# The value product of an attention slot split in two, and the side work of the slot moved between its pairs of score products

### What is the reference?

```python
x = x + attention(layernorm(x))            # 16 heads, head size 16, softmax over 512 keys
x = x + cross_attention(layernorm(x), ctx) # softmax(q ctx^T / 16) ctx
x = x + experts(layernorm(x))              # shared part + top 2 of 8 experts
```

### What does the change do?

`values`, `project_qk`, `project_v`, `project_out`, `context_logits` and `router` take a list of halves and do only those; the waits stand ahead of the first half and the signal behind the second. In a slot the first half of the value product (256 of the 512 columns, for the four heads) now stands behind the first pair and the second half behind the third pair. Halves of side work stand behind the second and the fourth pair; the transposes and the small products that are not halved stand behind one of the two. The value product thus has 8 matmuls of 256 columns in place of 4 of 512, with their weights loaded for each half.

```diff
-            def values(b, par, s):
+            def values(b, par, s, halves=range(2)):
 
                 g, kb = divmod(s, TB)
-                pe.wait_ge(exp_done, 64 * b + 4 * s + 4)
-                if s == 0:
-                    pe.wait_ge(v_done, 4 * (b + 1))
-                if kb == 0 and not (isinstance(b, int) and b == 0 and s == 0):
-
-                    pe.wait_ge(o_done, NG * b + g)
-                for j in range(GH):
-                    mm = pe.matmul(bank[6][32 * j:32 * j + 32, :], VO[par][:, kb, g * GH + j, :],
-                                   probs[:, kb % 2, j, :], start=(kb == 0), stop=(kb == TB - 1))
-                mm.then_inc(pv_done, 1)
+                if halves[0] == 0:
+                    pe.wait_ge(exp_done, 64 * b + 4 * s + 4)
+                    if s == 0:
+                        pe.wait_ge(v_done, 4 * (b + 1))
+                    if kb == 0 and not (isinstance(b, int) and b == 0 and s == 0):
+
+                        pe.wait_ge(o_done, NG * b + g)
+                for i in halves:
+                    q = slice(i * HB, (i + 1) * HB)
+                    for j in range(GH):
+                        mm = pe.matmul(bank[6][32 * j:32 * j + 32, q],
+                                       VO[par][:, kb, g * GH + j, :], probs[:, kb % 2, j, q],
+                                       start=(kb == 0 and i == 0),
+                                       stop=(kb == TB - 1 and i == 1))
+                if halves[-1] == 1:
+                    mm.then_inc(pv_done, 1)
...
                     for j in range(GH):
                         scores(b, par, s, j)
                         next(ahead, None)
-                        if j == 1:
+                        if j in (0, 2):
                             if s > 0:
-                                values(b, par, s - 1)
+                                values(b, par, s - 1, [j // 2])
                             elif prv:
-                                values(b - 1, 1 - par, SLOTS - 1)
-                            if prv2 and s == 10:
-                                in_end = count_rows(b - 2, in_end)
-                        if j == 2:
-                            if isinstance(b, int) and b == 0 and s < 4:
-                                in_mid = project_qk(1, s, in_mid)
-                            if prv2 and s in (2, 3):
-                                in_mid = front_transposes(b - 2, 1, s - 2, in_mid)
-                            if prv2 and s == 4:
-                                in_mid = router(b - 2, in_mid)
-                            if nxt and s in (5, 6):
-                                in_mid = project_v(b + 1, s - 5, in_mid)
-                            if nxt2 and s in (7, 8):
-                                in_mid = transposes(b + 2, s - 7, in_mid)
-                            if nxt2 and 9 <= s < 13:
-                                in_mid = project_qk(b + 2, s - 9, in_mid)
-                            if prv and s == 13:
-                                in_mid = context_logits(b - 1, in_mid)
-                            if prv and s == 14:
-                                in_mid = turn_probs(b - 1, in_mid)
-                            if prv and s == 15:
-                                in_mid = context_values(b - 1, 0, in_mid)
+                                values(b - 1, 1 - par, SLOTS - 1, [j // 2])
+                            continue
+                        if j == 1 and prv2 and s == 10:
+                            in_end = count_rows(b - 2, in_end)
+                        part = [j // 2]
+                        if isinstance(b, int) and b == 0 and s < 4:
+                            in_mid = project_qk(1, s, in_mid, part)
+                        if prv2 and s in (2, 3) and j == 1:
+                            in_mid = front_transposes(b - 2, 1, s - 2, in_mid)
+                        if prv2 and s == 4:
+                            in_mid = router(b - 2, in_mid, part)
+                        if nxt and s in (5, 6):
+                            in_mid = project_v(b + 1, s - 5, in_mid, part)
+                        if nxt2 and s in (7, 8) and j == 1:
+                            in_mid = transposes(b + 2, s - 7, in_mid)
+                        if nxt2 and 9 <= s < 13:
+                            in_mid = project_qk(b + 2, s - 9, in_mid, part)
+                        if prv and s == 13:
+                            in_mid = context_logits(b - 1, in_mid, part)
+                        if prv and s == 14 and j == 1:
+                            in_mid = turn_probs(b - 1, in_mid)
+                        if prv and s == 15 and j == 1:
+                            in_mid = context_values(b - 1, 0, in_mid)
+                        if prv and s == 15 and j == 3:
+                            in_end = context_values(b - 1, 1, in_end)
+                        if prv and s in (7, 8):
+                            in_end = project_out(b - 1, s - 7, in_end, part)
+                        if prv and s in (11, 12) and j == 3:
+                            in_end = front_transposes(b - 1, 0, s - 11, in_end)
...
-                    if prv and s in (7, 8):
-                        in_end = project_out(b - 1, s - 7, in_end)
-                    if prv and s in (11, 12):
-                        in_end = front_transposes(b - 1, 0, s - 11, in_end)
-                    if prv and s == 15:
-                        in_end = context_values(b - 1, 1, in_end)
...
```

The other functions are halved in the same way, `project_qk` by its two steps of the contraction and the others by their output tiles:

```diff
-            def project_qk(a, i, prev):
-                pe.wait_ge(xnT_done, KD * (a + 1))
-                misc_free(prev)
+            def project_qk(a, i, prev, ks=range(KD)):
+                if ks[0] == 0:
+                    pe.wait_ge(xnT_done, KD * (a + 1))
+                    misc_free(prev)
                 c = CHUNKS[i]
-                for k in range(KD):
+                for k in ks:
                     mm = pe.matmul(projected(a, i)[:], wqk[:, k, c * P:(c + 1) * P],
                                    xnT[0][:, k, :],
                                    start=(k == 0), stop=(k == KD - 1))
+                if ks[-1] < KD - 1:
+                    return prev
                 mm.then_inc(qkmm_done, 1)
                 return qk_done, 4 * a + i + 1
```

More of the change, by code:

```diff
@@ L605, in project_qk, with project_v @@
                                    start=(k == 0), stop=(k == KD - 1))
+                if ks[-1] < KD - 1:
+                    return prev
                 mm.then_inc(qkmm_done, 1)
                 return qk_done, 4 * a + i + 1
-            def project_v(a, i, prev):
-                misc_free(prev)
-                for t in range(2):
+            def project_v(a, i, prev, ts=range(2)):
+                if ts[0] == 0:
+                    misc_free(prev)
+                for t in ts:
                     for k in range(KD):
@@ L615, in project_v @@
                                        wv[:, k, :], start=(k == 0), stop=(k == KD - 1))
+                if ts[-1] < 1:
+                    return prev
                 mm.then_inc(vmm_done, 1)
@@ L657, in turn_heads, with project_out @@
                 return oT_done, KD * b + k + 1
[L659 to L662, removed]
+            def project_out(b, i, prev, ts=range(2)):
+                if ts[0] == 0:
+                    pe.wait_ge(oT_done, KD * (b + 1))
+                    misc_free(prev)
+                for t in ts:
                     for k in range(KD):
@@ L708, in front_transposes, with context_logits @@
                 return f_T, KD * (2 * a + r) + k + 1
[L710 to L715, removed]
+            def context_logits(a, prev, halves=range(2)):
+                if halves[0] == 0:
+                    pe.wait_ge(f_T, KD * (2 * a + 1))
+                    pe.wait_ge(ctx_in, 32 * (a + 1))
+                    misc_free(prev)
+                for t in range(2 * halves[0], 2 * halves[-1] + 2):
                     for k in range(KD):
@@ L719, in context_logits @@
                                        start=(k == 0), stop=(k == KD - 1))
+                if halves[-1] < 1:
+                    return prev
                 mm.then_inc(lg_done, 1)
@@ L740, in context_values, with router @@
                 return x2_done, TB * a + 2 * i + 2
[L742 to L745, removed]
+            def router(a, prev, halves=range(2)):
+                if halves[0] == 0:
+                    pe.wait_ge(f_T, KD * (2 * a + 2))
+                    misc_free(prev)
+                for t in range(2 * halves[0], 2 * halves[-1] + 2):
                     for k in range(KD):
```

### Where does the old version spend its time?

How to read it: one execution, slowest core, us unless ns; L and a number is a source line. 1 busy time by engine, 2 the same in 40 slices (tenths; PEclk the granted TensorE clock), 3 DMA queues, 4 the chain that set the end, 5 groups by cost and what they waited for, 6 DMA issues and landing times. The chain is left out here.

```text
span 942.5 us, 17671 instructions
## 1 busy us (share of the span) xinstructions
PE 855.8 (91%) x5232; PEld 514.9 (55%) x5232; DVE 656.9 (70%) x1551; ACT 592.9 (63%) x1259; POOL 320.9 (34%) x325
## 2 busy tenths in 40 slices
PE   4599999989999999998999999999984898999987
PEld 2223324435444543543544444336884898999987
DVE  3677678777868778878787787784683565666365
ACT  2236676666677567666666657787761676777654
POOL 1103221220264146226326403316275444455410
PEclk9669999999999999999999999999997999999999
DMA  3734942133135223314513613304423555454892
GB/s 115 166 61 110 201 117 74 40 96 69 44 113 100 50 79 102 96 51 131 79 44 119 132 47 98 123 2 140 135 74 85 146 170 164 137 147 125 230 231 95
DMA packets 103938, 102.15 MB, mean 108 GB/s; under 512 B 26646, under 2 KB 97558, under 8 KB 103574
## 3 DMA queue, kind: packets, MB, share of 16 engines
q1 hardware_dynamic: 91046, 78.93, 32.8%
q0 software_dynamic: 12800, 22.10, 8.4%
HBM read 59.68 MB, written 41.24 MB: 107 GB/s over the span
## 5 line engine op out<-in xcount | busy, mean ns | idle before, releaser
L1421 DVE TENSOR_REDUCE mneg<-bank 128x1 f32<-128x512 f32 x512 | 335.8, 683 | 112.1 <-PE bank L628 110.4
L1133 ACT ACTIVATE probs<-bank 128x512 f32<-128x512 f32 x512 | 284.2, 602 | 193.1 <-PE bank L683 191.6
L628 PE MATMUL bank<-KS,QS 96*128 96x512 bf16 x512 | 201.9, 396 | 25.8 <-DVE mneg L1421 15.2
L683 PE MATMUL bank<-QS,KS 98*128 98x512 bf16 x512 | 195.4, 384 | 2.3 <-ACT probs L1133 1.7
L696 PE MATMUL bank<-probs,VO 128*32 128x512 f32 x1024 | 136.4, 604 | 7.2 <-ACT o_sb L1079 6.7
L683 PEld LDWEIGHTS bank<-QS,KS 98*128 98x128 bf16 x512 | 50.5, 99 | 138.3 <-ACT probs L1133 74.6
L628 PEld LDWEIGHTS bank<-KS,QS 96*128 96x128 bf16 x512 | 50.1, 98 | 116.0 <-DVE mneg L1421 79.3
L2037 POOL DMA_INDIRECT y_rows<-yt,mt x72 | 69.0, 959 | 81.5 <-ACT yt L1317 81.2
L1970 POOL DMA_INDIRECT x_rows<-xn,rows_i x64 | 65.2, 1019 | 45.7 <-DVE rows_i L1629 27.7
L860 PE MATMUL bank<-w,xT 128*128 x432 | 71.9, 304 | 0.2 <-DVE xT L1873 0.2
L1960 POOL TENSOR_TENSOR rstd<-var,minus_half 128x4 f32<-128x4 f32 x16 | 17.7, 1109 | 154.3 <-DVE var L1484 154.3
(11 more groups left out here) (130 smaller groups left out, 1265.7 us busy)
## 6 DMA issues: line engine op xcount, KB each, us to landing
qk_parts<-parts SPq DMA_DIRECT2D x32, 384.0 KB, 2.5
QS<-qk_parts SPq DMA_DIRECT2D x192, 64.0 KB, 3.1
KS<-qk_parts SPq DMA_DIRECT2D x192, 64.0 KB, 3.1
xt<-x_rows SPq DMA_DIRECT2D x72, 128.0 KB
xs<-in_x SPq DMA_DIRECT2D x8, 512.0 KB, 5.7
x_turned<-xrT SPq DMA_DIRECT2D x8, 512.0 KB, 4.9
w<-in_w_t SPq DMA_DIRECT2D x2, 2048.0 KB, 9.8
got<-y_rows SPq DMA_DIRECT2D x8, 512.0 KB, 8.0
```

The source lines that it names most:

```text
L628: pe.matmul(bank[4 + n % 2][:], QS[par][0:KS_ROWS, m, q * P:(q + 1) * P], KS[par][0:KS_ROWS, m, :], start=True, stop=True).then_inc(mx_rea ...
L683: pe.matmul(bank[n % NSB][:], KS[par][0:KM_ROWS, h, kb * P:(kb + 1) * P], QS[par][0:KM_ROWS, h, :], start=True, stop=True).then_inc(s_read ...
L1133: act.activation(probs[:, s % 2, j, :], bank[(GH * s + j) % NSB][:], ACT.Exp, scale=HD ** -0.5).then_inc(exp_done, 1)
L1421: dve.tensor_reduce(mneg[:, g % 2, m % GH * TB + q:m % GH * TB + q + 1], bank[4 + n % 2][:], AX.X, ALU.max, negate=True).then_inc(max_done, 1)
```

### How long did it take before?

| what | value |
|---|---|
| median of 3 runs | 943.18 us (939.56 to 947.55) |
| the profiled execution's own time | 944.33 us |
| its span in the profile | 942.5 us |
| PE busy | 855.8 us (91%) |
| DVE busy | 656.9 us (70%) |
| ACT busy | 592.9 us (63%) |
| POOL busy | 320.9 us (34%) |
| value products (L696) | 1024 matmul records, mean 604 ns |
| score products (L683) and the ones for maxima (L628) | 512 each, mean 384 and 396 ns |

### What was predicted before the run?

The prediction took PE to set the pace in attention, busy 437 of 460 us. From 943 us it added 30 for the second visit, less 9 hidden in light slots and 8 of waits: 956 us, between 932 and 974.

### Faster or slower?

New time over old: 1.0268, so slower.

| | before | after |
|---|---|---|
| median time | 942.99 us (4 runs) | 968.77 us (4 runs, 966.59 to 970.1) |
| ratio | | 1.0268, interval 1.022 to 1.0316 |
| span of the profiled execution | 942.5 us | 964.8 us |
| attention, first score product to first product of the shared part | 593.5 us | 617.1 us |
| all behind it, to the start of the last matmul | 287.2 us | 286.6 us |

A forecast was written before the change was run, and what follows sets the result against it.

The forecast's parts named there:

- The price: PE time in attention for visiting the 32-column groups again for the second half: an estimated +30 us over 127 slots.
- a second entry: Entering and leaving the 32-column groups again for the value product's second half, expected to cost PE about 0.24 us.
- light slots: Attention slots without projections, where PE had slack, should hide about a third of the added PE time: -9 us.
- waits given back: Half of PE's waits in attention, 11.0 us for maxima and 5.5 us for copied value sums, would go: -8 us.
- new waits for ACT: The first half needs the slot before's last exponential one pair earlier, so some new waits eat into the gain; unsized.
- moved projections: Projections moved within attention's slots change no work; no time was given to them in the sum.
- The strongest way to the other side: Second entry cheap, weights loading behind the score product; most of 16.5 us waits vanish: about 928 us (over 1% faster: 0.25).
- The bound: In attention, a better order can give back at most PE's idle time, some 23 us of 460 us.

### Why was the prediction right in direction and price, and too hopeful on the waits?

**The main cause.** The change makes the kernel slower because PE visits the groups of 32 columns twice in each slot. A visit costs 0.09 us to enter, and about 0.14 us beside the streaming until the next product starts: the whole product took 0.998 us from its start to that of the next one and a half 0.571 us, while float32 streaming as in the projections would take 0.86 and 0.43 us. So the whole value product occupies PE for 1.09 us and its two halves for 1.32 us; over 127 products that is 29.6 us in a stage where PE is busy 437 of 460 us. Two runs show it. With the changed order, but the value product whole behind the first pair, the kernel took 939.91 us and not 968.77 us: 28.9 us less. With the eight half matmuls kept in one visit, the product took 1.003 us against 0.998 us, so the number of matmuls and weight loads is not the cost on PE. That kernel's median was 6 us above the kernel before for a reason that its trace does not show, so that even if those 6 us come with the number of matmuls, some 23 of the 28.9 us are the second visit's.

The Trainium skill, page "TensorEngine Tiling (Array Packing)", section "Key Properties", says that changing the tiling mode drains TensorE, and that different tiles work independently. The trace fits both: the half projections, which use the full array in float32, cost nothing extra (two matmul records took 0.860 us and four 1.717 us), while each half of the value product pays 0.23 us; and the eight records of 512 columns in four groups took 0.998 us together, where four of the full array took 1.717 us. What the 0.23 us is made of, no run here shows.

**The price was sized right.** The prediction read 0.24 us for a second entry from one value product and its neighbours, and 30 us for all. Measured were 0.23 us and 29.6 us.

**The gain on the other side was mis-sized.** Two terms, -9 us for light slots that would hide part of the price and -8 us for waits given back, were to leave +13 us. PE's waits in attention, counted from the starts of its matmul records, fell only from 56.1 to 51.0 us, by 5.1 us in place of 17, so that the kernel ended 25.8 us later, 12.8 us above the forecast: the wide range held it, and not the sum. Two things were wrong.

First, the place. The slots with projections were taken to be without gaps and the light ones to have slack. The starts of PE's records, as means over the third to the sixth batch, say otherwise (us per slot, slots 0 to 8 of the 16; projections stand in 5 to 8):

```
slot             0     1     2     3     4     5     6     7     8
time before   2.86  4.47  4.05  3.72  4.99  4.94  5.59  5.54  5.01
time after    3.30  4.54  4.95  3.97  5.18  4.93  5.26  5.26  5.26
waits before  0.01  1.52  0.33  0.01  0.00  0.26  0.59  0.54  0.01
waits after   0.22  1.35  1.00  0.02  0.05  0.02  0.02  0.02  0.02
```

Slots 6 and 7 got faster, by 0.33 and 0.28 us in spite of the second visit: before the change PE waited there for maxima, ahead of the third pair (0.39 and 0.53 us). With the side work alone in halves these waits are gone too, and the two slots took 5.10 and 5.06 us, so it is the halved side work that removes them. The busy times hid these waits, since a matmul record of 0.38 us covers 0.16 us of waiting behind 0.22 us of streaming. Of the light slots 0 to 4 only slot 1 had waited long (1.52 us), and it gave back 0.17 us; the five lost 1.9 us together, more than five second visits.

Second, new waits for ACT, which the prediction named but did not price. The waits of PE for maxima fell in the profile's list by 6.7 us (11.0 to 4.3), and by 21.9 us (31.5 to 9.6) with those under the modelled ends. Three others grew by 13.4 us in the list: for the copied value sums (5.5 to 10.7 us), for the context probabilities (2.6 to 6.9 us) and for the normalised rows (0.7 to 4.6 us). The value product, and the transposes of the probabilities and of the rows in slots 2 and 3, now stand one pair earlier in their slots. And with a projection's second half behind the fourth pair ACT waits longer for projections (13.2 us against 3.2), and in its program the copy of the sums stands behind the copy of such a projection:

```profile
434.32 0.69 ACT L1085 ACTIVATE qk<-bank,bqks 128x512 f32<-128x512 f32 x1 [0.48 <-PE bank L604]
...
434.77 0.38 PE L634 MATMUL bank<-KS,QS 96*128 96x512 bf16 x1
434.90 0.62 ACT L1092 ACTIVATE parts<-rest 128x512 bf16<-128x512 f32 x1
...
435.42 0.59 ACT L1100 ACTIVATE o_sb<-bank 128x512 f32<-128x512 f32 x1
...
436.15 0.64 PE L708 MATMUL bank<-probs,VO 128*32 128x256 f32 x8 [1.00 <-ACT o_sb L1100]
```

This is the changed kernel's timeline. ACT waits 0.48 us for the projection (L604), copies it, makes one further copy (L1092), then copies the sums until 436.01, and PE stands still for 1.00 us before the first half of the value product. With halved side work in both, moving the whole product from behind the second pair to behind the first cost 8.2 us (931.74 to 939.91 us), of which an estimated 1.7 us are a fall of TensorE's clock that the trace of the second one has.

The bound was too low as well: the prediction took PE's idle time, 23 of 460 us, for the most that an order could give back, while from the starts PE waited 56.1 of 593.5 us.

**The moved side work did change something.** The prediction said that the moved projections change no work, which holds (398.4 and 397.5 us of other work of PE), and gave their order little weight. With the value product left whole behind the second pair and the side work alone in halves, the kernel took 931.74 us, ratio 0.9884: 11 us faster than before, with waits of PE of 47.3 us against 56.1 us. With the split product beside it the halved side work is worth more: 992.4 us with the split product alone, where falls of the clock took an estimated 8.5 us, and 968.77 us with both. So the change joins a gain with a loss: halved side work alone brought -11 us, and the value product moved earlier and split put 37 us on top of that, 8.2 us of it for the early place and 28.9 us for the second visit.

**The strongest way to the other side did not happen.** It needed the second entry to be hidden behind the score product ahead of it. The gap of 0.09 us ahead of a half is the one that stood ahead of the whole, and PE's waits did not fall by most of what there was.

### What carries over to other kernels?

Before cutting a piece of work to interleave it finer, read what a visit costs besides its streaming: take the distance from the end of streaming of the matmul ahead to the start of the one behind, less the columns streamed. In this kernel work that uses the array as its neighbours do (the projections) was cut for nothing; work that uses it in another shape (the value product) paid again with each piece. And on an engine whose records overlap, add up the distances between starts to find waits: busy times had the slots with projections without gaps, and half a microsecond of waiting stood in slots 6 and 7.

### What did the runs show of the hardware that was not expected?

On PE, the small matmuls in groups of 32 columns paid by the visit and not by the instruction: 16 records of 256 columns in one visit took 1.003 us, 8 of 512 took 0.998 us, and 8 of 256 took 0.57 us.

In the kernel with the split product and the side work in one piece, TensorE's granted clock fell from 2.4 to 1.2 GHz once in each of five batches, for 3.4 us each; in one of them PE had been busy 13.99 of the 14 us ahead of the fall. The kernel before has no such fall from 62 to 665 us of its span, nor has the changed kernel from 60 to 687 us (granted clock 1.00 in both); the kernel with halved side work and the whole value product behind the first pair has one, at 559 us. The five falls cost an estimated 8.5 us; what made the clock fall was not tried.
